# Pair 0 of a two-layer attention and expert kernel: reciprocals ahead of copies, and another order of the first loads

**Profiler page.** The page is one execution under the profiler, slowest core; times in us unless marked ns, Lnnn a source line. Parts: engine busy times, 40 slices in busy tenths (PEclk is TensorE's granted clock), DMA queues, the critical chain, the costliest instruction groups (busy, mean ns, idle before and its releaser), DMA issues.

```text
span 814.8 us, 11938 instructions
## 1 busy us (share of the span) xinstructions
PE 660.3 (81%) x3210; PEld 467.3 (57%) x3211; DVE 487.1 (60%) x1713; ACT 308.6 (38%) x1004; POOL 293.1 (36%) x283
## 2 busy tenths in 40 slices
PE   3668698988989899889539999994561689897987
PEld 3446576676766677667425565653220457675765
DVE  2432887377864887556436777773485464646453
ACT  1523666366726664445211111110131336262531
POOL 0210754243314321511267778102876502121210
PEclk9558999999999999989759999998785589999999
DMA  8898000000000000204543212111200100000000
GB/s 302 296 386 278 1 1 1 11 5 1 1 8 20 0 0 0 87 1 153 176 130 97 62 51 62 39 45 46 80 30 33 47 1 1 14 1 14 1 14 13
DMA packets 45073, 51.12 MB, mean 63 GB/s; under 512 B 8373, under 2 KB 37689, under 8 KB 44768
## 3 DMA queue, kind: packets, MB, share of 16 engines
q1 hardware_dynamic: 40128, 44.09, 16.4%
q0 software_dynamic: 4896, 6.47, 3.0%
HBM read 34.91 MB, written 16.52 MB: 63 GB/s over the span
## 4 chain that ended last, share of the span: by engine, by line
PE 43%; issue 24%; POOL 13%; DVE 11%; ACT 6%; DMA 2%; SPq 1%; POOLq 0%; DVEq 0%; ACTq 0%
PE bank L1082 10%; PE bank L1117 5%; PE bank L1638 4%; POOL swapped L823 3%; PE bank L402 3%; POOL kv_new L828 2%; PE bank L1670 2%; ACT experts_w_w L1908 2%; POOL experts_w_w L1256 2%; PE bank L425 2%; PE bank L1601 1%; POOL routed_rows L844 1%; DVE experts_w_w L1829 1%; PE bank L350 1%; PE bank L1108 1%
## 5 line engine op out<-in xcount | busy, mean ns | idle before, releaser
L1082 PE MATMUL bank<-experts_w_w,xT 128*128 x184 | 88.5, 605 | 2.1 <-DVE xT L1124 2.1
L823 POOL TENSOR_TENSOR swapped<-swapped,const 128x512 f32<-128x512 f32 x40 | 50.8, 1275 | 97.7 <-ACT swapped L768 97.5
L828 POOL TENSOR_TENSOR kv_new<-kv_new,kv_old 128x512 f32<-128x512 f32 x32 | 33.3, 1039 | 98.2 <-DVE kv_old L721 98.2
L402 PE MATMUL bank<-normedT,ffn_wq_wo 128*128 128x256 f32 x256 | 64.8, 401 | 0.0
L1524 POOL TENSOR_TENSOR experts_w_w<-experts_w_w,ffn_row_inv 128x512 f32<-128x512 f32 x24 | 24.7, 1039 | 109.6 <-DVE ffn_row_inv L1763 109.6
L733 ACT ACTIVATE probs<-probs,neg_max 128x128 f32<-128x128 f32 x128 | 49.8, 390 | 32.5 <-DVE neg_max L531 31.2
L436 PE MATMUL bank<-ffn_wq_wo,ffn_oT 128*128 128x256 f32 x256 | 61.2, 382 | 0.7 <-ACT ffn_oT L809 0.7
L402 PEld LDWEIGHTS bank<-normedT,ffn_wq_wo 128*128 128x128 f32 x256 | 50.2, 201 | 13.1 <-issue 6.7
L733 ACT ACTIVATE kv_new<-kv_new,kv_old 128x128 f32<-128x128 f32 x128 | 49.8, 390 | 20.4 <-DVE kv_old L554 19.9
L436 PEld LDWEIGHTS bank<-ffn_wq_wo,ffn_oT 128*128 128x128 f32 x256 | 46.1, 190 | 7.7 <-ACT ffn_oT L809 2.2
L1082 PEld LDWEIGHTS bank<-experts_w_w,xT 128*128 128x128 f32 x184 | 33.8, 195 | 27.5 <-issue 26.4
(11 more groups left out here) (254 smaller groups left out, 1519.5 us busy)
## 6 DMA issues: line engine op xcount, KB each, us to landing
routed_rows<-kv_old SPq DMA_DIRECT2D x17, 512.0 KB, 7.6
experts_w_w<-in_w SPq DMA_DIRECT2D x16, 512.0 KB, 10.3
ffn_wq_wo<-in_w SPq DMA_DIRECT2D x8, 512.0 KB, 6.1
x_in<-routed_rows SPq DMA_DIRECT2D x23, 128.0 KB, 2.1
expert_rows<-cond_v_masked SPq DMA_DIRECT2D x23, 128.0 KB, 1.7
ffn_wq_wo<-in_wq SPq DMA_DIRECT2D x1, 2048.0 KB, 10.1
ffn_wq_wo<-in_wo SPq DMA_DIRECT2D x1, 2048.0 KB, 15.3
x_in<-in_x SPq DMA_DIRECT2D x4, 256.0 KB, 6.6
```

The costliest lines, as they stand in the source:

```text
L402: last = nc.tensor.matmul(b[:, i * 256:(i + 1) * 256], w, xnT[:, k, :], start=(k == 0), stop=(k == KC - 1))
L823: g.tensor_tensor(sw, sw, sin_b.unsqueeze(1).broadcast_to([P, 4, P]), ALU.mult).then_inc(sin_ready, 1)
L828: g.tensor_tensor(pr, pr, cinv[:, n % 3, :].unsqueeze(2).broadcast_to([P, 4, P]), ALU.mult)\
L1082: last = te.matmul(b[:, :], rowsT[:, k % 2, q, :], w13[:, w, bass.ds(e, 1), q, :], start=(q == 0), stop=(q == KC - 1))
```

**Timings so far.**

- Time, median of 3 runs: 820.55 us
- Profiled execution: time: 816.83 us
- Profiled execution: span: 814.8 us
- TensorE busy (matmul): 660.3 us, 81%
- VectorE busy: 487.1 us, 60%
- ScalarE busy: 308.6 us, 38%
- GpSimd busy: 293.1 us, 36%
- First matmul starts: 11.88 us
- Pair 1 (first transposes) starts: 64.30 us

**Reference program.**

```python
q, k, v = proj(x, Wq), proj(x, Wk), proj(x, Wv)      # 16 heads of 16
q = q * minimum(cond_1, 4.0)
scores = einsum('bhqd,bhkd->bhqk', q, k) / sqrt(16)
attn = softmax(where(causal, scores, lowest))
y = einsum('bhqk,bhkd->bqhd', attn, v).reshape(b, s, 256) @ Wo.T
# x = x + _L0_ffn_ref(y): RMS norm, attention of 16 heads, gate, 8 experts
# x = x + _L1_ffn_ref(_L1_cond_ref(x)): paged attention, 8 experts and a shared one
```

**Modification.** The first 147 columns of the constants (identity, two parity masks, row number, sequence base) now form a load of their own. ScalarE issues this load, `beta`, the weight of k and the rest of the constants; SyncE issues x first, then the weights of q and v, and then what is left. Each reader waits for the load it uses. The small operations for cache places move on VectorE behind the first copy, and the two memsets to the front. In the first pass the reciprocal of a unit stands ahead of the copy of the unit before it, and behind the mask of the unit after it; the other passes keep their order.

```diff
--- before.py
+++ after.py
@@ -23,8 +23,9 @@
 NEG = -1.0e30
 
 
-CONST_COLS = dict(ident=P, causal=P, older=P, cos=P, sin=P, ones=P, before=P, key_row=P, expert=64,
-                  expert8=64, below=64, tile_no=TILES0 * E0, even=1, odd=1, row=1, seq_base=16)
+CONST_COLS = dict(ident=P, even=1, odd=1, row=1, seq_base=16, causal=P, older=P, cos=P, sin=P, ones=P, before=P,
+                  key_row=P, expert=64, expert8=64, below=64, tile_no=TILES0 * E0)
+CONST_FIRST = P + 19
 CONST_AT, _n = {}, 0
 for _k, _w in CONST_COLS.items():
     CONST_AT[_k] = (_n, _w)
@@ -162,6 +163,11 @@
 
 
         consts_loaded = sem("consts_loaded")
+        ident_loaded = sem("ident_loaded")
+        beta_loaded = sem("beta_loaded")
+        cwq_loaded = sem("cond_wq_loaded")
+        cwk_loaded = sem("cond_wk_loaded")
+        cwv_loaded = sem("cond_wv_loaded")
         neg_half_ready = sem("neg_half_ready")
         beta_ready = sem("beta_ready")
         cond_w_loaded = sem("cond_w_loaded")
@@ -322,6 +328,8 @@
             pe, te = nc.tensor, nc.tensor
             drained(pe, Ac, i, "xT")
             for use, w in (("cq", 0), ("ck", 1)):
+                if isinstance(i, int) and i == 0:
+                    pe.wait_ge((cwq_loaded, cwk_loaded)[w], 16)
                 b = claim(Ac, i, use)
                 for fc in range(KC):
                     for k in range(KC):
@@ -329,6 +337,8 @@
                                          start=(k == 0), stop=(k == KC - 1))
                 last.then_inc(full_sem(Ac, use), 1)
             b = claim(Ac, i, "cv")
+            if isinstance(i, int) and i == 0:
+                pe.wait_ge(cwv_loaded, 16)
             for s in range(2):
                 for k in range(KC):
                     last = te.matmul(b[:, s * 256:(s + 1) * 256], xT[:, k, s * P:(s + 1) * P], w_c[:, 2, k, :],
@@ -480,6 +490,7 @@
 
         def A_pe(it, ffn, cond, tail):
 
+            pe = nc.tensor
             lag = lag_of(ffn)
             for t_ in range(STEPS_A + lag):
                 u, v = ffn_unit(t_), cond_unit(t_)
@@ -492,6 +503,9 @@
                     pe_values_proj(it, 1)
                 if t_ == 0 and cond:
                     pe_cond_proj(it + 1)
+                if t_ == 0 and isinstance(it, int) and it == -1:
+                    pe.wait_ge(consts_loaded, 16)
+                    pe.wait_ge(cond_w_loaded, 64)
                 if cond and v in (0, 2, 4, 6):
                     pe_cond_scores(it + 1, v // 2)
                 if ffn:
@@ -681,6 +695,11 @@
             last = link(v.tensor_copy(slots_i[:, :, bass.ds(i * 2, 2)], slots_f[:, :, :]))
             assert last == ROUTE_STEPS
 
+        def dve_cond_inv(it, n):
+
+            nc.vector.wait_ge(cond_probs, it * NU + (n + 1))
+            nc.vector.reciprocal(cinv[:, n % 3, :], csum[:, n % 3, :]).then_inc(cond_inv, 1)
+
         def A_dve(it, ffn, cond, tail):
             lag = lag_of(ffn)
             for t_ in range(STEPS_A + lag):
@@ -689,14 +708,25 @@
                     dve_tail(it - 1, t_)
                 if cond and t_ == 0:
                     dve_cond_start(it + 1)
+                if t_ == 0 and isinstance(it, int) and it == -1:
+                    nc.vector.wait_ge(beta_loaded, 16)
+                    nc.vector.tensor_scalar(beta[:, :], beta[:, :], 4.0, CHD ** -0.5, ALU.min, ALU.mult)\
+                        .then_inc(beta_ready, 1)
                 if cond:
                     dve_cond_late(it + 1, t_ - lag)
                 if cond and t_ - lag == 11:
                     dve_xnT(it + 1, 0)
+                if cond and t_ == 0 and isinstance(it, int) and it == -1:
+                    nc.vector.wait_ge(consts_loaded, 16)
+                    places_dve()
                 if cond and t_ == 0:
                     dve_cond_keys(it + 1)
+                if cond and t_ == 0 and isinstance(it, int) and it == -1:
+                    nc.vector.wait_ge(cond_w_loaded, 64)
                 if cond and 0 <= v < NU:
                     dve_cond_mask(it + 1, v)
+                if cond and not ffn and 0 <= v - lag < NU:
+                    dve_cond_inv(it + 1, v - lag)
                 if tail and t_ > 0:
                     dve_tail(it - 1, t_)
                 if ffn:
@@ -715,10 +745,8 @@
                     dve_pick(it - 1, t_ - 9)
                 if tail and t_ == 11:
                     dve_slots(it, it - 1)
-                if cond and 0 <= v - lag < NU:
-                    n = v - lag
-                    nc.vector.wait_ge(cond_probs, (it + 1) * NU + (n + 1))
-                    nc.vector.reciprocal(cinv[:, n % 3, :], csum[:, n % 3, :]).then_inc(cond_inv, 1)
+                if cond and ffn and 0 <= v < NU:
+                    dve_cond_inv(it + 1, v)
                 if ffn and 0 <= u < NU:
                     dve_scale_probs(it, u)
             if cond:
@@ -1006,8 +1034,6 @@
                 ins.then_inc(place_step, 1)
                 dve.wait_ge(place_step, steps[0])
 
-            v.memset(cv[:, :, :, :], 0.0).then_inc(cv_zero, 1)
-            v.memset(kv_old[:, 0:ZERO_TILES, :], 0.0).then_inc(zero_ready, 1)
             v.memset(place[:, :], 0.0)
             v.tensor_scalar(first_free[:, :], c("expert")[:, 0:E0], float(CAP * P), None, ALU.mult)
             dve.wait_ge(kvl_loaded, 16)
@@ -1968,12 +1994,11 @@
 
         @block.sync
         def _(sp):
-            sp.dma_start(const[:, :], t["const"]).then_inc(consts_loaded, 16)
+            sp.dma_start(x_in[:, :, :], t["x"][0:2, :, :].rearrange("s p d -> p s d")).then_inc(x_loaded, 16)
+            sp.dma_start(w_c[:, 0, :, :], t["cWq"].rearrange("(c p) n -> p c n", p=P)).then_inc(cwq_loaded, 16)
+            sp.dma_start(w_c[:, 2, :, :], t["cWv"].rearrange("(c p) n -> p c n", p=P)).then_inc(cwv_loaded, 16)
             sp.dma_start(kvl[:, :], t["kv_lens"].rearrange("(o n) -> o n", o=1).broadcast_to([P, NSEQ])).then_inc(kvl_loaded, 16)
-            sp.dma_start(x_in[:, :, :], t["x"][0:2, :, :].rearrange("s p d -> p s d")).then_inc(x_loaded, 16)
-            for i, n in enumerate(("cWq", "cWk", "cWv", "cWo")):
-                sp.dma_start(w_c[:, i, :, :], t[n].rearrange("(c p) n -> p c n", p=P)).then_inc(cond_w_loaded, 16)
-            sp.dma_start(beta[:, :], t["cond_1"].rearrange("b o -> o b").broadcast_to([P, NSEQ])).then_inc(cond_w_loaded, 16)
+            sp.dma_start(w_c[:, 3, :, :], t["cWo"].rearrange("(c p) n -> p c n", p=P)).then_inc(cond_w_loaded, 16)
             sp.dma_start(norm1[:, :], t["norm1"].rearrange("(c p) -> p c", p=P), allow_slow_non_contiguous=True).then_inc(cond_w_loaded, 16)
             sp.dma_start(norm2[:, :], t["norm2"].rearrange("(c p) -> p c", p=P), allow_slow_non_contiguous=True).then_inc(cond_w_loaded, 16)
             sp.dma_start(gate0[:, :, :], t["gate0"].rearrange("(c p) n -> p c n", p=P)).then_inc(cond_w_loaded, 16)
@@ -2082,6 +2107,10 @@
 
         @block.scalar
         def _(act):
+            act.dma_start(const[:, 0:CONST_FIRST], t["const"][:, 0:CONST_FIRST]).then_inc(ident_loaded, 16)
+            act.dma_start(beta[:, :], t["cond_1"].rearrange("b o -> o b").broadcast_to([P, NSEQ])).then_inc(beta_loaded, 16)
+            act.dma_start(w_c[:, 1, :, :], t["cWk"].rearrange("(c p) n -> p c n", p=P)).then_inc(cwk_loaded, 16)
+            act.dma_start(const[:, CONST_FIRST:], t["const"][:, CONST_FIRST:]).then_inc(consts_loaded, 16)
             act.wait_ge(beta_ready, 1)
             act.wait_ge(cv_zero, 1)
             A_run(act, A_act)
@@ -2098,10 +2127,9 @@
 
         @block.vector
         def _(dve):
-            dve.wait_ge(consts_loaded, 16)
-            places_dve()
-            dve.wait_ge(cond_w_loaded, 128)
-            nc.vector.tensor_scalar(beta[:, :], beta[:, :], 4.0, CHD ** -0.5, ALU.min, ALU.mult).then_inc(beta_ready, 1)
+            nc.vector.memset(cv[:, :, :, :], 0.0).then_inc(cv_zero, 1)
+            nc.vector.memset(kv_old[:, 0:ZERO_TILES, :], 0.0).then_inc(zero_ready, 1)
+            dve.wait_ge(ident_loaded, 16)
             A_run(dve, A_dve)
             B_dve()
             dve.wait_ge(written_in, 32)
@@ -2123,8 +2151,7 @@
 
         @block.tensor
         def _(pe):
-            pe.wait_ge(consts_loaded, 16)
-            pe.wait_ge(cond_w_loaded, 128)
+            pe.wait_ge(ident_loaded, 16)
             A_run(pe, A_pe)
             pe.wait_ge(expert_w_loaded, 16 * 2 * E0)
             pe.wait_ge(tile_e_ready, 1)
```

**Outcome.** Faster: a run takes 1.1% less time than it did.

| | before | with the change |
|---|---|---|
| Time, median | 819.25 us (815.45 to 824.69, 4 runs) | 811.39 us (806.24 to 816.37, 4 runs) |
| Ratio | | 0.9886, 95% interval 0.9836 to 0.9935 |
| Profiled execution: time, span | 816.83, 814.8 us | 816.37, 814.4 us |
| First matmul | 11.88 us | 4.15 us |
| First projection | 13.75 us | 6.96 us |

The account below looks back on a forecast made before the run. The chain on pair 0, up to 64.30 us, was held bound by the wait for loads, then the VectorE, GpSimd and TensorE round. Loads 6 us plus reciprocals 5 us make 11 us: 809.5 us predicted, range 804 to 816.

Parts of the forecast that it names:

- the three outcomes named: Whole kernel: chances 0.74 for faster by over 1%, 0.23 for within 1%, 0.03 for slower by over 1%.
- The start, counted at 6 us: First loads: transposes need only x and identity, start at about 5 us, projections at 6.5 instead of 13.75; 6 us.
- The reciprocals ahead of the copies, counted at 5 us: First pass: scaling runs beside earlier matmuls, next transposes about 2 us sooner for each of three scalings; 5 us.
- its lower end: Period of the first pass: TensorE busy 6.02 of 8.00 us at clock 0.50, so not far below 6.9 us.
- wait for the mask behind the copy: First pass: the next scores still wait for this mask, which keeps back about 0.8 us of the reciprocals' gain.
- The clock: Projections at the start: the clock may rise later in them, one way some of the loads' gain may be lost.
- Later passes keep their order and should start that much earlier; the transfers behind them have slack.: Behind the first pass: the summed gain of 11 us should carry through the later passes.

**Why the prediction was right, and where it wasn't.**

The forecast was 809.5 us, 11 us less than 820.55; measured were 811.39 us, 7.9 us under the 819.25 of the kernel before beside it (ratio 0.9886, interval 0.9836 to 0.9935). That is inside the range of 804 to 816 us and just over 1% faster, the likeliest of the three outcomes named, though the interval doesn't exclude a gain of under 1%. The main cause of the shorter time is that pair 0 is through earlier: pair 1 starts at 54.69 and 51.64 us in two profiles of the changed kernel, against 64.30, 63.47 and 64.91 us in three of the kernel before.

- **The start, counted at 6 us.** The step was right and a little small: TensorE was to begin its transposes of x at 5 us and the projections at 6.5 instead of 13.75. TensorE had waited for the last of the small loads at 11.88 us. Now it starts at 4.15 us, and the first projection at 6.96, because the weight of q lands after the transposes are done. (The 5 and 6.5 us didn't fit each other: in the profile of before 1.87 us lie between the two starts.) With the new loads alone pair 1 started at 56.93 us, 7.4 us earlier. Separate waits with the old order and one queue brought the first projection from 13.75 to 9.95 us; order and the second queue did the rest.
- **The reciprocals ahead of the copies, counted at 5 us.** With them alone pair 1 started at 59.23 us, 5.07 us earlier, of which up to 1 us is the clock of the two executions. The period of two units of scores went from 8.00 to 6.87 us at a granted clock of 0.50, where 6.9 had been given as its lower end. The limit behind that figure was only in part the one named. The forecast let the next scores wait for the mask behind the copy. In the first profile of the change they don't; the copy itself ends the last wait of the period, because the transposes of two units share a bank of the matmul output, and the second wait 0.88 us for it. In the second profile, at a higher clock, the scores do wait for the mask, but for 0.22 us. So that 6.9 us fits so well is in part luck.
- **The clock.** The forecast feared for the projections. They took 5.29 us against 5.24 in the first pair of profiles, and over all profiles 5.29 to 6.68 with the new loads or waits and 5.24 to 6.69 with the old, so the change doesn't lengthen them. What the clock changes is the worth of the rest. From the first projection to pair 1 the changed kernel took 47.73 us at a granted clock of 0.61 and 44.18 us at 0.74. The kernel before took 50.55 us at 0.63 and 49.62 us at 0.72. At the lower clocks that is a gain of 2.8 us, at the higher of 5.4; the forecast of 5 us had one size for both.
- **"Later passes keep their order and should start that much earlier; the transfers behind them have slack."** This is the step that failed, as a step from the first pass to the end. The passes did start earlier, and no transfer stood in the way. But the time behind them isn't one number, in either kernel. In the stage of the routed experts of layer 0 GpSimd's add of x (128x2048, 4.5 us) can begin just behind one of the operations in which VectorE compares cache places. That compare then takes 5.7 us instead of 1.3, TensorE runs out of work behind it, and the stage takes 156.6 us instead of 150.7. The profiled execution of the changed kernel had this collision and that of before had not. It isn't the change that makes it: the unaltered kernel, profiled at 824.56 us, had it too, with 156.60 us in the stage, and at 820.07 us had not, with 150.72.

What goes with the collision in every profile is a later rise of TensorE's clock at the start of that stage. In each of the four profiles with the full collision TensorE's granted clock went from 0.50 to 1.00 only 7.3 to 7.7 us behind the start of the stage, and the first eight products took 6.52 to 6.71 us; in the six without a long compare it was 5.6 to 6.2 us, and 5.67 to 5.97 for the products. That moves the compares against GpSimd's gathers from the cache, which had begun 4.4 us ahead of the stage in every profile, and the add stands right behind the gathers. No run changed the clock alone, so this is a reading of the profiles and not an experiment.

The stage with the collision is 5.7 to 5.9 us longer, but that isn't the whole difference between two executions. The last stretch of the kernel, most of layer 1 behind its projections, took 185.3 us at a granted clock of 0.92 to 190.9 us at 0.87, over all profiles. It was over 190 us in three of the four with the full collision and 187.57 in the fourth, and 185.3 to 188.5 in the others. Whether the collision has a part in that wasn't tried. The passes ahead of the stage go the other way; the last of them took 91.4 to 91.5 us in executions with the collision and 92.4 to 93.3 without.

So kernels are best compared at like executions. With the collision the changed kernel starts the routed experts at 408.77 and 407.30 us and the kernel before at 417.56, a gain of 8.8 to 10.3 us. In executions without it, the changed kernel (with a wait ahead of the add that held nothing) starts them at 409.34 us and the kernel before at 420.90 and 421.70, a gain of 11.6 to 12.4. The forecast of 11 us lies between the two, so up to that stage it held. A second pair of runs points the same way. With the add made to wait in both, run side by side on the same chip, the changed kernel took 806.74 us (805.16 to 808.36, 4 runs) and the kernel before 818.89 us (815.59 to 820.87, 10 runs), 12.1 us apart. In the kernel before the add then overlapped a compare without stopping it, and the four times of the other may have missed the collision without the wait.

The measured 7.9 us is short of that. That the collision is the reason is argued, not shown: a median of four runs hangs on how many of them met it, and for the changed kernel's four that is known of the profiled one alone. Unchanged runs of 824.12 us and more are taken to be those with the collision from the one that was profiled, and because they were gone when the add was moved. The clock of the last stretch is the other candidate, and no run separates the two.

The Trainium skill, "SBUF — State Buffer", section "Who interferes with whom", says that a VectorE instruction with two SBUF inputs contends with a GpSimd instruction that reads SBUF, and its section "SBUF: two separate sides" that the one which starts first has the shared ports for its whole length and the other blocks fully. The trace agrees with the full block: the compare took 5.66 us, about the add's 4.52 and its own 1.28 in a row, and where the compare was 0.24 us ahead the add took 5.42 us. That the first to start wins isn't borne out by the records to that precision: a compare recorded 0.03 to 0.05 us ahead of the add lost, one 0.24 us ahead won.

**What to carry to other kernels.**

An engine's first wait is worth a look at what ends it: here the first projection came 3.8 us earlier by waiting only for the loads that the first instructions read, before any order was changed. In an in-order queue, put a small operation that another engine waits for ahead of a copy that waits for that engine; then look for the next limit, which here was one bank for two units of scores. When a gain in an early stage doesn't arrive at the end, compare the later stages of several profiles of both kernels, and look at the spread of the times before blaming the change: here the times of the unchanged kernel fell into two groups, 816.14 to 819.91 and 824.12 to 826.40 us, and the profiled execution with the longer time had an operation that met another one on its way.

**What the runs showed of the hardware.**

- Two operations that meet by rhythm alone can make one kernel have two times. The compare on VectorE (two inputs, 128x1024) and the add on GpSimd (128x2048) don't share their time, one is held for the whole of the other: 5.65 to 5.67 us for the compare in four profiles (1.27 to 1.28 alone), with starts 0.03 to 0.05 us apart; 5.42 us for the add (4.53 alone) where the compare had started 0.24 us earlier; 4.42 us for the compare where the add had 3.3 us left, 1.93 us where it had 0.8 us left. In all of these where the add won, the compare ended 1.09 to 1.10 us behind the add's end.
- GpSimd's gathers lengthen beside the same compare: 0.94 to 0.95 us alone and 1.75 to 1.78 us where one began 0.3 us after a compare. Four gathers, one of them long, take 5.82 us, exactly the period of the compares, so the two engines stay in step once they are; where the last of the 64 gathers stands in that step decided whether the add met the compare. The compares keep the period of 5.82 us after the last gather too.
- A granted clock that rose 2 us later went with a stage 6 us longer. Ahead of the routed experts TensorE waited 11.5 us for a load and its granted clock was 0.50. It rose to 1.00 between 5.6 and 6.2 us behind the start of the stage in the six profiles without a long compare, and 7.3 to 7.7 us behind it in the four with the full collision and the one with a gather left out. The first eight products took 5.67 to 5.97 us and 6.52 to 6.75 us. What sets the moment of the rise isn't shown.
- In the profiles with the full collision the last pass of stage A, ahead of the routed experts, had taken 91.4 to 91.5 us, in those without it 92.4 to 93.3 us, in both kernels. In the first profile of the change and in that of before the granted clock of that pass was 0.87 and 0.85.
